# New instruction orders and PSUM banks for a fused cross-attention and expert-FFN kernel

## What was changed

The five lists that hold the orders of TensorE, ScalarE, VectorE, GpSimd and the DMA queue are replaced. Each holds the same units as before, in another order; on TensorE many units also stand on other banks. No line of code changes. The core of the diff, with lines of all five lists (the start of each, the start of the second batch's scores, and the end of TensorE's):

```diff
 PE_ORDER = """
-KT:0.0@4 KT:0.1@4 VT:0.0@0 KT:0.2@4 KT:0.3@4 VT:0.1@0 VT:0.2@0 XT:0.0@6 XT:0.1@4 XT:0.2@7 XT:0.3@5 VT:0.3@0
+KT:0.0@4 VT:0.0@0 KT:0.1@4 KT:0.2@4 KT:0.3@4 VT:0.1@0 VT:0.2@0 XT:0.0@6 XT:0.1@4 XT:0.2@7 XT:0.3@5 VT:0.3@0
...
-T:0.1@5 T:0.2@4 Kb:2.1@7 T:0.3@6 MT:1.0@5 B:1.10@0 Ka:2.2@4 Kb:2.2@4 B:1.11@0 LG:0.0@5 W1a:0.0@6 W1b:0.0@6
-S:1.0@0 W1a:0.1@4 S:1.1@2 W1a:0.2@7 GT:0.0@5 B:1.12@0 W1b:0.1@4 W1b:0.2@7 GB:0.0@5 B:1.13@0 GB:0.1@4 W1a:0.3@6
-W1b:0.3@6 GB:0.2@4 GB:0.3@7 B:1.14@0 W2a:0.0@5 S:1.2@6 W2a:0.1@4 B:1.15@0 W2b:0.0@5 W2b:0.1@4 S:1.3@6 S:1.4@0
-PV:1.0@3 S:1.5@4 W2a:0.2@2 S:1.6@6 W2b:0.2@2 W2a:0.3@1 W2b:0.3@1 S:1.7@4 Ka:2.3@2 S:1.8@6 S:1.9@4 Kb:2.3@2
+Kb:2.1@5 T:0.2@7 MT:1.0@4 B:1.10@0 T:0.3@6 Ka:2.2@4 Kb:2.2@4 B:1.11@0 W1a:0.0@6 LG:0.0@5 W1b:0.0@6 S:1.0@0
+W1a:0.1@4 S:1.1@0 W1a:0.2@7 B:1.12@0 GT:0.0@5 W1b:0.1@4 W1b:0.2@7 GB:0.0@5 GB:0.1@4 B:1.13@0 W1a:0.3@6 GB:0.2@7
+W1b:0.3@6 B:1.14@0 GB:0.3@4 W2a:0.0@5 S:1.2@6 W2a:0.1@4 B:1.15@0 W2b:0.0@5 W2a:0.2@6 W2b:0.1@4 S:1.3@0 PV:1.0@7
+S:1.4@4 W2a:0.3@2 S:1.5@0 W2b:0.2@6 S:1.6@4 W2b:0.3@2 S:1.7@0 Ka:2.3@3 S:1.8@4 Kb:2.3@3 S:1.9@0 S:1.10@4
...
-W2b:2.3@6 W1a:3.0@3 W1b:3.0@3 W1a:3.1@7 W1b:3.1@7 GT:3.0@0 W1a:3.2@1 GB:3.0@0 GB:3.1@7 GB:3.2@2 GB:3.3@5
-W1a:3.3@4 W1b:3.2@1 W1b:3.3@4 W2a:3.0@7 W2a:3.1@6 W2a:3.2@1 W2b:3.0@7 W2a:3.3@4 W2b:3.1@6 W2b:3.2@1 W2b:3.3@4
+W1a:3.1@5 W1b:3.0@7 W1a:3.2@3 W1b:3.1@5 GT:3.0@6 W1b:3.2@3 GB:3.0@7 GB:3.1@1 GB:3.2@2 GB:3.3@5 W2b:2.3@4
+W1a:3.3@6 W1b:3.3@6 W2a:3.0@3 W2a:3.1@2 W2a:3.2@6 W2b:3.0@3 W2a:3.3@7 W2b:3.1@2 W2b:3.2@6 W2b:3.3@7
 ACT_ORDER = """
-CTh:0.0 PKh:0.0 PKh:0.1 CTh:0.1 CTh:0.2 PKh:0.2 PQh:0.0 PVh:0.0 PKh:0.3 CTh:0.3 PVh:0.1 Kh:0.0 Kh:0.1 Kh:0.2
+CTh:0.0 PKh:0.0 PKh:0.1 PVh:0.0 PVh:0.1 CTh:0.1 PKh:0.2 CTh:0.2 PVh:0.2 PKh:0.3 CTh:0.3 PQh:0.0 Kh:0.0 Kh:0.1
...
 POOL_ORDER = """
-KR:0.0 IV:0.0 PQl:0.1 IV:1.0 PQl:0.2 CTl:1.0 CTl:1.1 CTl:1.2 CTl:1.3 PQl:0.3 WOl:0.0 W1l:0.0 W2l:0.0 AB:0.0
+KR:0.0 IV:0.0 PQl:0.1 PQl:0.2 CTl:1.0 CTl:1.1 CTl:1.2 CTl:1.3 IV:1.0 PQl:0.3 WOl:0.0 AB:0.0 AB:0.1 W2l:0.0
...
 SP_ORDER = """
-LC:0.0 LK:0.0 LC:0.1 LC:0.2 LK:0.1 LK:0.2 LQ:0.0 LB:0.0 LC:0.3 LV:0.0 LX:0.0 LK:0.3 LX:0.1 LI:0.0 LV:0.1 LX:0.2
-LX:0.3 LS:0.0 LQ:0.1 LV:0.2 LV:0.3 LX:1.0 LQ:0.2 LC:1.0 LQ:0.3 SKK:0.0 LO:0.0 L1:0.0 SKK:0.1 L2:0.0 LR:0.0
+LC:0.0 LK:0.0 LK:0.1 LV:0.0 LC:0.1 LV:0.1 LC:0.2 LK:0.2 LK:0.3 LX:0.0 LC:0.3 LV:0.2 LQ:0.0 LX:0.1 LX:0.2 LB:0.0
+LQ:0.1 LX:0.3 LV:0.3 LI:0.0 LX:1.0 LQ:0.2 LC:1.0 LS:0.0 SKK:0.0 LQ:0.3 LO:0.0 L1:0.0 SKQ:0.0 LR:0.0 L2:0.0
```

More of the change, by code:

```diff
@@ L30 @@
-PV:0.1@7 S:0.5@0 S:0.6@4 S:0.7@2 XT:1.3@6 S:0.8@0 PV:0.2@7 MT:0.1@4 S:0.9@2 PV:0.3@7 S:0.10@0 S:0.11@2 PV:0.4@5
-S:0.12@0 DEN:0.0@4 S:0.13@6 S:0.14@2 PV:0.5@5 S:0.15@6 S:0.16@0 S:0.17@2 PV:0.6@5 PV:0.7@5 S:0.18@0 S:0.19@2
-Qa:1.0@7 S:0.20@0 S:0.21@4 S:0.22@2 PV:0.8@6 DEN:0.1@0 S:0.23@4 Qb:1.0@7 S:0.24@2 S:0.25@4 PV:0.9@6 PV:0.10@6
-S:0.26@2 S:0.27@4 Qa:1.1@7 Qb:1.1@7 B:1.0@0 PV:0.11@6 PV:0.12@4 PV:0.13@4 B:1.1@0 Va:2.0@6 Qa:1.2@5 S:0.28@2
-S:0.29@0 Qb:1.2@5 S:0.30@2 Vb:2.0@6 S:0.31@0 Va:2.1@7 B:1.2@0 DEN:0.2@5 PV:0.14@4 PV:0.15@4 DEN:0.3@5 Va:2.2@6
@@ L35 @@
-Vb:2.1@7 B:1.3@0 Vb:2.2@6 OP:0.0@7 B:1.4@0 OP:0.1@5 PO:0.0@7 PO:0.1@5 B:1.5@0 OP:0.2@6 PO:0.2@6 OP:0.3@4
-PO:0.3@4 B:1.6@0 Va:2.3@5 Qa:1.3@4 Ka:2.0@7 B:1.7@0 Kb:2.0@7 Qb:1.3@4 B:1.8@0 Vb:2.3@5 T:0.0@6 Ka:2.1@7 B:1.9@0
-T:0.1@5 T:0.2@4 Kb:2.1@7 T:0.3@6 MT:1.0@5 B:1.10@0 Ka:2.2@4 Kb:2.2@4 B:1.11@0 LG:0.0@5 W1a:0.0@6 W1b:0.0@6
-S:1.0@0 W1a:0.1@4 S:1.1@2 W1a:0.2@7 GT:0.0@5 B:1.12@0 W1b:0.1@4 W1b:0.2@7 GB:0.0@5 B:1.13@0 GB:0.1@4 W1a:0.3@6
-W1b:0.3@6 GB:0.2@4 GB:0.3@7 B:1.14@0 W2a:0.0@5 S:1.2@6 W2a:0.1@4 B:1.15@0 W2b:0.0@5 W2b:0.1@4 S:1.3@6 S:1.4@0
@@ L65 @@
-W2a:2.0@6 W2b:2.0@6 W2a:2.1@0 W2a:2.2@4 T:3.0@3 T:3.1@2 W2b:2.1@0 T:3.2@5 T:3.3@1 W2b:2.2@4 W2a:2.3@6 LG:3.0@5
-W2b:2.3@6 W1a:3.0@3 W1b:3.0@3 W1a:3.1@7 W1b:3.1@7 GT:3.0@0 W1a:3.2@1 GB:3.0@0 GB:3.1@7 GB:3.2@2 GB:3.3@5
-W1a:3.3@4 W1b:3.2@1 W1b:3.3@4 W2a:3.0@7 W2a:3.1@6 W2a:3.2@1 W2b:3.0@7 W2a:3.3@4 W2b:3.1@6 W2b:3.2@1 W2b:3.3@4
+KT:0.0@4 VT:0.0@0 KT:0.1@4 KT:0.2@4 KT:0.3@4 VT:0.1@0 VT:0.2@0 XT:0.0@6 XT:0.1@4 XT:0.2@7 XT:0.3@5 VT:0.3@0
+Qa:0.0@5 Qb:0.0@5 B:0.0@0 Qa:0.1@7 Qb:0.1@7 B:0.1@0 Qa:0.2@4 Qb:0.2@4 B:0.2@0 Ka:1.0@6 Va:1.0@5 B:0.3@0 Kb:1.0@6
@@ new lines @@
+Vb:1.0@5 B:0.4@0 Va:1.1@7 Vb:1.1@7 B:0.5@0 BO:0.0@4 B:0.6@0 Va:1.2@6 Qa:0.3@7 B:0.7@0 Vb:1.2@6 XT:1.0@5 B:0.8@0
+Va:1.3@6 Qb:0.3@7 B:0.9@0 Ka:1.1@4 Vb:1.3@6 B:0.10@0 MT:0.0@6 XT:1.1@7 Kb:1.1@4 B:0.11@0 Ka:1.2@5 B:0.12@0
+Kb:1.2@5 S:0.0@6 B:0.13@0 S:0.1@4 XT:1.2@7 Ka:1.3@6 B:0.14@0 S:0.2@4 Kb:1.3@6 S:0.3@4 B:0.15@0 PV:0.0@7 S:0.4@4
+PV:0.1@7 S:0.5@0 S:0.6@4 S:0.7@2 S:0.8@0 PV:0.2@7 MT:0.1@6 XT:1.3@4 S:0.9@2 PV:0.3@7 S:0.10@0 S:0.11@2 PV:0.4@5
+S:0.12@0 S:0.13@6 S:0.14@2 PV:0.5@5 DEN:0.0@4 S:0.15@6 S:0.16@0 S:0.17@2 PV:0.6@5 PV:0.7@5 S:0.18@0 S:0.19@2
@@ new lines @@
+Qa:1.0@7 S:0.20@0 S:0.21@4 S:0.22@2 PV:0.8@6 DEN:0.1@0 S:0.23@4 Qb:1.0@7 S:0.24@2 S:0.25@4 PV:0.9@6 PV:0.10@6
+S:0.26@2 S:0.27@4 Qa:1.1@7 Qb:1.1@7 B:1.0@0 PV:0.11@6 PV:0.12@4 PV:0.13@4 B:1.1@0 Qa:1.2@5 Va:2.0@6 S:0.28@2
+S:0.29@0 Qb:1.2@5 S:0.30@2 Va:2.1@7 S:0.31@2 Vb:2.0@6 B:1.2@0 DEN:0.2@5 PV:0.14@4 PV:0.15@4 DEN:0.3@5 Vb:2.1@7
+Va:2.2@4 B:1.3@0 Vb:2.2@4 OP:0.0@5 B:1.4@0 OP:0.1@6 PO:0.0@5 B:1.5@0 PO:0.1@6 OP:0.2@5 B:1.6@0 PO:0.2@5 OP:0.3@4
+B:1.7@0 PO:0.3@4 Qa:1.3@5 Va:2.3@6 Qb:1.3@5 Vb:2.3@6 B:1.8@0 T:0.0@7 Ka:2.0@4 Kb:2.0@4 Ka:2.1@5 B:1.9@0 T:0.1@6
@@ new lines @@
+Kb:2.1@5 T:0.2@7 MT:1.0@4 B:1.10@0 T:0.3@6 Ka:2.2@4 Kb:2.2@4 B:1.11@0 W1a:0.0@6 LG:0.0@5 W1b:0.0@6 S:1.0@0
+W1a:0.1@4 S:1.1@0 W1a:0.2@7 B:1.12@0 GT:0.0@5 W1b:0.1@4 W1b:0.2@7 GB:0.0@5 GB:0.1@4 B:1.13@0 W1a:0.3@6 GB:0.2@7
+W1b:0.3@6 B:1.14@0 GB:0.3@4 W2a:0.0@5 S:1.2@6 W2a:0.1@4 B:1.15@0 W2b:0.0@5 W2a:0.2@6 W2b:0.1@4 S:1.3@0 PV:1.0@7
+S:1.4@4 W2a:0.3@2 S:1.5@0 W2b:0.2@6 S:1.6@4 W2b:0.3@2 S:1.7@0 Ka:2.3@3 S:1.8@4 Kb:2.3@3 S:1.9@0 S:1.10@4
+MT:1.1@6 PV:1.1@7 PV:1.2@7 DEN:1.0@0 S:1.11@2 PV:1.3@7 PV:1.4@6 S:1.12@4 S:1.13@2 S:1.14@0 Ka:3.0@7 S:1.15@2
@@ new lines @@
+S:1.16@0 PV:1.5@6 S:1.17@2 S:1.18@4 PV:1.6@6 S:1.19@0 S:1.20@2 PV:1.7@6 S:1.21@0 PV:1.8@4 S:1.22@0 DEN:1.1@6
+S:1.23@2 PV:1.9@4 S:1.24@0 S:1.25@2 XT:2.0@5 PV:1.10@4 XT:2.1@6 Kb:3.0@7 XT:2.2@5 S:1.26@0 PV:1.11@4 S:1.27@2
+PV:1.12@6 XT:2.3@5 S:1.28@0 PV:1.13@6 S:1.29@2 DEN:1.2@1 S:1.30@4 S:1.31@2 PV:1.14@6 Qa:2.0@5 PV:1.15@6 Qb:2.0@5
+Qa:2.1@6 B:2.0@0 DEN:1.3@4 Qb:2.1@6 Qa:2.2@5 B:2.1@0 Qb:2.2@5 Qa:2.3@4 B:2.2@0 Qb:2.3@4 OP:1.0@6 B:2.3@0
+PO:1.0@6 OP:1.1@5 B:2.4@0 OP:1.2@4 PO:1.1@5 OP:1.3@6 B:2.5@0 PO:1.2@4 Va:3.0@5 PO:1.3@6 Vb:3.0@5 B:2.6@0
@@ new lines @@
+Va:3.1@6 T:1.0@4 Vb:3.1@6 Ka:3.1@5 B:2.7@0 Kb:3.1@5 T:1.1@7 Va:3.2@4 Vb:3.2@4 B:2.8@0 MT:2.0@6 T:1.2@5 T:1.3@6
+Va:3.3@7 B:2.9@0 Vb:3.3@7 S:2.0@4 LG:1.0@6 S:2.1@2 W1a:1.0@4 B:2.10@0 S:2.2@6 W1a:1.1@5 W1b:1.0@4 W1b:1.1@5
+B:2.11@0 GT:1.0@6 W1a:1.2@4 GB:1.0@6 GB:1.1@5 B:2.12@0 GB:1.2@7 GB:1.3@6 W1b:1.2@4 W1a:1.3@5 B:2.13@0 W1b:1.3@5
+W2a:1.0@4 S:2.3@0 S:2.4@2 S:2.5@6 W2a:1.1@5 W2b:1.0@4 W2b:1.1@5 B:2.14@0 W2a:1.2@7 S:2.6@4 W2b:1.2@7 B:2.15@0
+XT:3.0@4 PV:2.0@5 XT:3.1@6 W2a:1.3@7 S:2.7@0 W2b:1.3@7 S:2.8@2 PV:2.1@5 S:2.9@0 XT:3.2@4 S:2.10@2 S:2.11@6
@@ new lines @@
+PV:2.2@5 PV:2.3@5 PV:2.4@2 S:2.12@6 XT:3.3@3 S:2.13@0 S:2.14@4 PV:2.5@2 MT:2.1@7 PV:2.6@2 DEN:2.0@1 S:2.15@6
+Qa:3.0@4 S:2.16@6 S:2.17@0 Qb:3.0@4 PV:2.7@2 S:2.18@6 DEN:2.1@0 S:2.19@4 PV:2.8@7 S:2.20@2 S:2.21@4 PV:2.9@7
+S:2.22@2 S:2.23@4 S:2.24@0 S:2.25@2 S:2.26@4 Qa:3.1@6 B:3.0@0 Qb:3.1@6 DEN:2.2@5 Qa:3.2@4 B:3.1@0 Qb:3.2@4
+Ka:3.2@5 B:3.2@0 PV:2.10@7 Kb:3.2@5 B:3.3@0 PV:2.11@7 Qa:3.3@6 B:3.4@0 S:2.27@4 Qb:3.3@6 B:3.5@0 PV:2.12@5
+Ka:3.3@4 B:3.6@0 Kb:3.3@4 PV:2.13@5 B:3.7@0 OP:2.0@7 B:3.8@0 MT:3.0@4 OP:2.1@4 S:2.28@0 S:2.29@2 S:2.30@0
@@ new lines @@
+S:2.31@2 PV:2.14@5 S:3.0@0 S:3.1@2 S:3.2@0 B:3.9@0 DEN:2.3@6 PV:2.15@5 B:3.10@0 OP:2.2@5 B:3.11@0 PO:2.0@7
+PO:2.1@4 PO:2.2@5 B:3.12@0 OP:2.3@7 S:3.3@4 PO:2.3@7 PV:3.0@6 S:3.4@0 S:3.5@4 PV:3.1@6 S:3.6@2 S:3.7@4 B:3.13@0
+S:3.8@4 PV:3.2@6 PV:3.3@6 S:3.9@4 B:3.14@0 S:3.10@6 T:2.0@4 T:2.1@5 S:3.11@6 B:3.15@0 S:3.12@6 PV:3.4@4 PV:3.5@4
+T:2.2@5 S:3.13@2 MT:3.1@0 S:3.14@6 S:3.15@0 T:2.3@2 PV:3.6@4 DEN:3.0@7 PV:3.7@4 S:3.16@0 S:3.17@2 S:3.18@6
+LG:2.0@5 W1a:2.0@4 S:3.19@2 W1b:2.0@4 S:3.20@0 S:3.21@6 PV:3.8@5 PV:3.9@5 S:3.22@2 S:3.23@6 DEN:3.1@1 PV:3.10@5
@@ new lines @@
+S:3.24@6 W1a:2.1@0 S:3.25@2 S:3.26@6 W1b:2.1@0 PV:3.11@5 GT:2.0@7 PV:3.12@6 S:3.27@2 GB:2.0@7 DEN:3.2@4 S:3.28@0
+GB:2.1@7 W1a:2.2@5 W1a:2.3@4 S:3.29@2 W1b:2.2@5 S:3.30@0 S:3.31@2 W1b:2.3@4 OP:3.0@1 PV:3.13@6 PV:3.14@6
+DEN:3.3@5 PV:3.15@6 GB:2.2@4 GB:2.3@3 OP:3.1@5 OP:3.2@6 PO:3.0@1 PO:3.1@5 PO:3.2@6 OP:3.3@0 PO:3.3@0 W2a:2.0@4
+W2b:2.0@4 W2a:2.1@1 T:3.0@5 W2a:2.2@7 T:3.1@2 W2b:2.1@1 T:3.2@0 T:3.3@5 W2b:2.2@7 W2a:2.3@4 LG:3.0@6 W1a:3.0@7
+W1a:3.1@5 W1b:3.0@7 W1a:3.2@3 W1b:3.1@5 GT:3.0@6 W1b:3.2@3 GB:3.0@7 GB:3.1@1 GB:3.2@2 GB:3.3@5 W2b:2.3@4
@@ L68 @@
+W1a:3.3@6 W1b:3.3@6 W2a:3.0@3 W2a:3.1@2 W2a:3.2@6 W2b:3.0@3 W2a:3.3@7 W2b:3.1@2 W2b:3.2@6 W2b:3.3@7
 """
 ACT_ORDER = """
-CTh:0.0 PKh:0.0 PKh:0.1 CTh:0.1 CTh:0.2 PKh:0.2 PQh:0.0 PVh:0.0 PKh:0.3 CTh:0.3 PVh:0.1 Kh:0.0 Kh:0.1 Kh:0.2
```

(3 more changed lines are left out.)

90 lines of the change are left out of this document (54 added, 36 removed).

## The computation

```python
x = x + xattn(layernorm(x), ctx, ctx, Wq, bq, Wk, bk, Wv, bv, Wo, bo)   # 32 batches, 512 x 512, 16 heads of 32
x = x + ffn(layernorm(x), Wg, bg, W1, W2)

# xattn: q, k, v = projections; per head
scores = einsum('bhqd,bhkd->bhqk', q, k) / sqrt(32)
x = einsum('bhqk,bhkd->bhqd', softmax(scores), v)       # then x @ Wo.T + bo

# ffn: 8 experts of rank 64, the two best per token
logits = xf @ Wg.T + bg
top_gates, top_idx = top_k(logits, 2); top_gates = softmax(top_gates)
h = gelu(einsum('nd,erd->enr', xf, W1))
eout = 2.0 * einsum('enr,edr->ned', h, W2)
out = sum(top_gates[:, :, None] * eout[top_idx], axis=1)
```

## The kernel as it stood

| | |
|---|---|
| time before, median of 3 runs | 486.92 us (485.84 to 487.1) |
| time of the profiled execution | 489.12 us |
| span of the slowest core in it | 487.3 us (cores 479.5 to 487.3 us) |
| TensorE busy | 461.3 us (95%), 2676 matmuls |
| VectorE busy | 391.9 us (80%) |
| ScalarE busy | 286.9 us (59%) |
| GpSimd busy | 191.6 us (39%) |
| the chain that ended last | TensorE 73%, VectorE 16%, issue 4%, ScalarE 3% |

### Its profile

How to read it: one execution, slowest core, us unless ns; L and a number is a source line. 1 busy time by engine, 2 the same in 40 slices (tenths; PEclk the granted TensorE clock), 3 DMA queues, 4 the chain that set the end, 5 groups by cost and what they waited for, 6 DMA issues and landing times.

```text
span 487.3 us, 7383 instructions; the slowest of 8 cores (479.5 to 487.3 us)
## 1 busy us (share of the span) xinstructions
PE 461.3 (95%) x2676; PEld 177.4 (36%) x2676; DVE 391.9 (80%) x435; ACT 286.9 (59%) x395; POOL 191.6 (39%) x209
## 2 busy tenths in 40 slices
...
GB/s 216 284 188 225 182 38 115 1 66 25 128 66 1 32 36 44 131 65 1 1 66 86 57 12 39 49 23 1 89 70 114 32 2 2 1 1 0 44 0 130
DMA packets 28819, 32.43 MB, mean 67 GB/s; under 512 B 5472, under 2 KB 19936, under 8 KB 28784
## 3 DMA queue, kind: packets, MB, share of 16 engines
...
...
## 4 chain that ended last, share of the span: by engine, by line
PE 73%; DVE 16%; issue 4%; ACT 3%; DMA 1%; SPq 1%; POOL 1%; ACTq 0%; DVEq 0%; POOLq 0%
PE banks L908 16%; PE banks L910 15%; PE banks L909 15%; PE banks L1056 9%; PE banks L1046 8%; DVE maxima L832 8%; PE banks L1025 4%; DVE shared L848 3%; PE banks L1064 3%; ACT shared L645 2%; PE banks L1079 2%; DMA shared<-wv_t 1%; PE banks L968 1%; PE banks L1107 1%; POOL xT_lo L512 1%
## 5 line engine op out<-in xcount | busy, mean ns | idle before, releaser
L832 DVE TENSOR_REDUCE maxima<-banks 128x4 f32<-128x2048 f32 x64 | 146.3, 2286 | 24.1 <-PE banks L1025 23.6
L645 ACT ACTIVATE shared<-banks 128x1024 f32<-128x1024 f32 x128 | 126.0, 1024 | 40.9 <-PE banks L1046 39.3
L848 DVE TENSOR_TENSOR shared<-shared 128x2048 f32<-128x2048 f32 x48 | 111.5, 2325 | 8.3 <-PE banks L1056 4.2
L1046 PE MATMUL banks<-q_stack,k_stack 97*128 97x512 f16 x256 | 72.5, 393 | 5.1 <-ACT shared L645 4.4
L1056 PE MATMUL banks<-shared,v_buf 128*32 128x512 f32 x512 | 68.4, 628 | 1.2 <-DVE xT_lo L816 1.0
L500 POOL TENSOR_TENSOR o_buf<-den_blocks,o_buf 128x512 f32<-128x512 f32 x16 | 30.2, 1887 | 67.1 <-DVE den_blocks L861 62.6
L504 POOL TENSOR_TENSOR o_lo<-o_buf,o_hi 128x512 f16<-128x512 f32 x16 | 23.9, 1495 | 47.1 <-ACT o_hi L660 47.1
L1046 PEld LDWEIGHTS banks<-q_stack,k_stack 97*128 97x128 f16 x256 | 21.3, 98 | 56.4 <-ACT shared L645 25.6
L463 POOL TENSOR_TENSOR ln_tmp<-ln_tmp,minus_half 128x2 f32<-128x2 f32 (+1 forms) x36 | 16.3, 454 | 59.3 <-DVE ln_tmp L729 57.5
L908 PE MATMUL banks<-ctxT_hi,wk_hi 128*128 128x512 f16 x64 | 25.5, 398 | 7.1 <-DVE wk_lo L778 7.1
L1025 PE MATMUL banks<-k_buf,q_buf 32*128 32x512 f16 x256 | 26.2, 396 | 3.8 <-DVE maxima L832 2.2
...
## 6 DMA issues: line engine op xcount, KB each, us to landing
...
```

The lines of the kernel that those rows point to most:

```text
L645: act.activation(probs(s)[:, 2 * pr:2 * pr + 2, :], banks[:, bank:bank + 2, :], ACT.Exp, scale=EXP_SCALE).then_inc(exp_done.sem, 1)
L832: dve.tensor_reduce(maxima[:, HT * g:HT * g + HT, qt], banks[:, bank:bank + HT, :], AX_X, ALU.max)\
L848: dve.tensor_tensor(probs(TT * g), probs(TT * g), probs(n), ALU.add).then_inc(sum_s.sem, 1)
L1046: last = pe.matmul(banks[:, bank + j, :], k_stack[0:STACK + 1, h, P * kt:P * kt + P], q_stack[0:STACK + 1, h, :], start=True, stop=True)
```

## Measured

New time over old: 0.9918, so faster.

The changed kernel takes 482.34 us (median of 5 runs, 482.01 to 483.98) against 486.92 us (5 runs, 485.84 to 488.09). The ratio is 0.9918, 95% interval 0.9895 to 0.9941.

The account below looks back on a forecast made before the run. TensorE was taken as the bound, busy 461.3 of 487.3 us. Savings of 1.2 (start) + 1.0 (300 to 400 us) + 0.2 (before 100 us) = 2.4 us gave 486.9 - 2.4 = 484.5 us, between 480.5 and 488.5.

Parts of the forecast that it names:

- every busy time stays and only the idle time of TensorE can move: Whole kernel: same instructions on the same tiles, only orders and banks permuted, so only TensorE's 26.0 us idle can move.
- the start saves 1.2 us, by covering two short waits: Start: key row third, value row 0 fourth, its product between key products; covers waits of 0.93 and 0.28 us.
- 1 us comes back from 300 to 400 us, and a few tenths before 100 us: Where VectorE leads: 1 us of 7.6 us TensorE idle at 300 to 400 us, 0.2 us before 100 us.
- new banks make scores wait for their own exponential: Score banks, strongest way to slower: four new waits of up to 1.5 us, 490.5 us; chance of slower 0.23.

## Review

### Why the prediction was right in its range and wrong in its reasons

The main cause of the measured 4.6 us is TensorE's clock, which was granted in full in the middle of the changed kernel and not in that of the kernel before; whether the new order brought that about stays open. In the two profiles of the result the kernel before had, on the slowest core, three stretches (45 to 65, 125 to 142.5, 200 to 220 us) with a mean granted clock of 0.87, 0.84 and 0.86, and the changed kernel had 1.00 in all three; the parts of the work that hold them became 6.6 us shorter. On another chip, where neither gives a sign of such stretches, the kernel before takes 480.4 us and the changed one 481.2 and 481.6: the change of order alone brought nothing there.

The parts of the change, on chips without such stretches, by kernels that take the new order for one part of the time alone:

| part in the new order | time | before | difference |
|---|---|---|---|
| start, to about 38 us | 482.3 | 480.5 | +1.85 |
| end, from about 345 us | 477.75 | 480.5 | -2.7 |
| middle and end | 479.6 | 480.5 | -0.85 |
| start and middle (another chip) | 484.8 | 480.4 | +4.5 |

Middle and end less the end is the middle: -0.85 + 2.7 = +1.85 us. The sum of start, middle and end is 1.85 + 1.85 - 2.7 = +1.0 us, and the whole change measured 481.4 - 480.4 = +1.0 us. That the two agree to a tenth is luck: each difference is known to about 0.9 to 1.6 us. The gain of the end and the cost of the start are clear of that; the middle, 1.4 to 1.9 us as the ratios or the medians are taken, is just at its edge, and 4.5 - 1.85 = 2.65 us by the last row. A middle that costs about as much would also fit the slowest core of the result, where 8.2 us of lost clock came back as 6.6 us.

Point by point:

- That every busy time stays and only the idle time of TensorE can move. This step failed. Idle time of TensorE went from 26.0 to 25.6 us and busy time from 461.3 to 454.6 us. The clock was in the rows read beforehand (0.97, 0.97 and 0.93 in the stretches of 100 us) and was taken as given. The core spans pointed at it too: the cores of one die ended at 481.5 us with a clock of 0.981, those of the other at 484.1 with 0.970 (medians).
- That the start saves 1.2 us, by covering two short waits. Wrong in sign: the new start alone costs 1.85 us. The load order was right for the key row. But the low part of the value row stands on VectorE behind a unit that needs context row 1, which is now the fifth load. It waited from 8.44 us to 12.49 us with its operand ready, and TensorE waited 2.2 us where it had waited 0.93 and 0.28. The step looked at when data arrive and not at what stands ahead in the queue of the engine between. Behind that wait TensorE was granted a clock of 0.57 from 14 to 18 us, which costs another 1.7 us. In the traces of the five kernels with the new start a clock of 0.50 is granted somewhere between 12 and 20 us on 22 of 40 cores, in those of the five with the old start on none.
- That 1 us comes back from 300 to 400 us, and a few tenths before 100 us. Wrong: from 300 to 400 us TensorE is idle 8.9 us for 7.6, and from the first maximum of the third batch to the last of the fourth the slowest core took 155.3 us for 154.9. VectorE is busy 94.78 of 100 us from 300 to 400 us, so it leads there, as expected. From 75 to 100 us TensorE is idle 2.3 us for 2.2.
- What was not in the sum at all is the clock at the end, 2.7 us by the order of the end alone (a part of it lies before 400 us). Under the old order TensorE is busy 2.35 of 5 us at about 390 us, and is then granted 0.50 (1.2 GHz) for 5 us, just when the transposes and score products that had piled up could run. What it waits for are exponentials of ScalarE, and the one that it waited for last began only when VectorE had done a maximum and a sum. Core 5 before, its waits from 380 to 393 us and the chain that leads to the last of them:

```profile
PE banks L1046 <- ACT shared L645: 2.6, 2, 1.5
...
386.68 2.29 DVE maxima L832
388.97 2.21 DVE shared L848
...
391.28 1.03 ACT shared L645
...
392.36 1.03 PE banks L1046 x2
```

  Under the new order the same waits of core 5 are

```profile
PE banks L1046 <- ACT shared L645: 0.9, 2, 0.5
```

  and it is busy 3.99 of 5 us and keeps 2.4 GHz. It isn't one core alone: between 380 and 400 us a clock of 0.50 is granted on 37 of the 40 cores of the five traced kernels with the old end, and on none of the 40 with the new end. An estimate from these granted clocks puts the work lost behind 340 us at 3.0 to 4.5 us per core under the old end and 1.3 to 1.5 us under the new one, which is the size of the 2.7 us. The Trainium skill, "TensorE: Matmul & The Clock Gate", section "HAM oscillation — how this bites in real kernels", says that gaps of idle TensorE bring the low clock and that work ought to be arranged so that they don't. The trace agrees with that rule: the 0.50 stands behind the stretch with TensorE busy 2.35 of 5 us, and not behind the one with 3.99. Both kernels are granted 0.50 once more from about 365 us, behind 5 us with TensorE busy 3.19 before and 3.12 after.
- That new banks make scores wait for their own exponential, as the way to a slower kernel: it didn't come. Waits of scores for exponentials sum to 3.5 us in eight, none above 0.7 us, where they were 4.4 us in seven, up to 1.5.

So the forecast of 484.5 us, and its direction, were met (482.34 us) by a mechanism that wasn't in it, and that is luck. On the other chip where the whole change was timed, its two runs show no gain at all.

What stays open: why the changed kernel had none of the three stretches in the runs of the result. Both kernels had one at 0.81 from about 20 to 30 us there, five runs of each agree in time, and the five of the changed kernel show clocks of 0.983 to 0.994. That its order keeps them away fits but wasn't shown, since no counted run of the kernel before on the four chips of the experiments gives a sign of them. The Trainium skill, same page, section "Seeing it yourself", tells of a peak-current limit that takes a whole die to 13/16 of the clock once three of its cores run dense matmuls, and holds it while the load lasts. The level, 0.81, agrees, and so does the reach of three of the four stretches of the kernel before: those at about 20, 50 and 200 us came on all four cores of both dies. The rest doesn't: at 125 to 142.5 us cores 4 and 5 read 0.84 and cores 6 and 7 of the same die 1.00, the stretches ended after 5 to 15 us with TensorE still busy, and 58 counted runs of the same kernel on four chips show no core under a mean clock of 0.982.
